# Graph attention on eight cores: totals by adding transfers, four low halves on GpSimd, six walls turned into masks

### What is the reference?

```python
def _l2norm(v):
    return v / jnp.maximum(jnp.sqrt(jnp.sum(v * v, axis=-1, keepdims=True)), 1e-8)

h = jnp.maximum(_layernorm(x, axis=-1), 0.0)          # x: 4096 x 128
cos = _l2norm(h) @ _l2norm(y).T                       # y: 4096 x 128
P = softmax(cos + (1.0 - adj) * -1e10, axis=-1)       # adj: 4096 x 4096, 0 or 1
out = x + 0.5 * (P @ y) + 0.5 * h
```

### Which lines change?

Six tiles (18, 22, 24, 26, 28, 30) are masked by VectorE instead of walled, which takes six matmuls from TensorE and six `absent` tiles from GpSimd. The low halves of v of batches 3, 5, 6 and 7 go from VectorE (one instruction each) to GpSimd (two each), and ScalarE makes the high halves of the later batches up to three steps earlier. The eight additions by which GpSimd summed y are replaced: a plain transfer copies half of y (16 tiles, 1.05 MB) within SBUF, and three transfers that add, issued by GpSimd, fold 16 + 16 tiles, 8 + 8 and 4 + 4; GpSimd adds the last four tiles. The scale of the second half of y comes earlier in GpSimd's order.

```diff
-WALL_TILES = (6, 7, 8, 9, 10, 11, 12, 14, 15, 17, 18, 20, 22, 24, 26, 28, 30)
+WALL_TILES = (6, 7, 8, 9, 10, 11, 12, 14, 15, 17, 20)
+POOL_V = (3, 5, 6, 7)
+V_HI_STEPS = {5: 1, 9: 2, 12: 3, 17: 4, 19: 5, 22: 6, 26: 7}
+V_LO_STEPS = {9: 2, 17: 4}
...
+        scaled_y = sb("scaled_y", [P, BATCH, D])
...
-        y_fold = sb("y_fold", [P, BATCH, D])
+        y_fold = sb("y_fold", [P, MT // 2, D])
...
             for k in range(6, MT // ADJ_STEPS):
                 load_adj(k)
+            for i in range(4):
+                sp.wait_ge(y_landed[i], 16)
+            sp.dma_start(y_fold[:], y_sb[:, 0:MT // 2, :]).then_inc(fold_copied, 16)
...
-            def fold(b):
-                pool.wait_ge(folded, b + 1)
-                pool.tensor_tensor(y_fold[:], y_fold[:], batch(y_sb, b), ALU.add).then_inc(folded, 1)
+            def v_low(b):
+
+                done = POOL_V.index(b)
+                pool.wait_ge(v_hi_done, b + 2)
+                if done > 0:
+                    pool.wait_ge(v_low_done, done)
+                pool.tensor_scalar(scaled_y[:], batch(y_sb, b), scale_of(b * BATCH), 0.0, ALU.mult,
+                                   ALU.add).then_inc(scaled_done, 1)
+                pool.wait_ge(scaled_done, done + 1)
+                pool.tensor_tensor(batch(v, b)[:, :, D + 1:VW], scaled_y[:], batch(v, b)[:, :, 0:D],
+                                   ALU.subtract).then_inc(v_low_done, 1)
+
+            def fold_second_half():
+
+                pool.wait_ge(fold_copied, 16)
+                pool.wait_ge(y_landed[4], 16)
+                pool.dma_start(y_fold[:], y_sb[:, MT // 2:MT, :], accum_op=ALU.add).then_inc(fold_added, 16)
+
+            def fold_dma(half, done):
+
+                pool.wait_ge(fold_added, 16 * done)
+                pool.dma_start(y_fold[:, 0:half, :], y_fold[:, half:2 * half, :],
+                               accum_op=ALU.add).then_inc(fold_added, 16)
...
             absences(15)
-            fold(0)
+            v_low(3)
             absences(17)
-            fold(1)
+            scale(1)
             y_scales(6)
             to_unit(6)
-            absences(18)
-            scale(1)
+            to_unit(7)
             absences(20)
-            fold(2)
-            to_unit(7)
-            absences(22)
-            fold(3)
-            fold(4)
-            absences(24)
-            fold(5)
-            absences(26)
-            fold(6)
-            fold(7)
-            absences(28)
+            fold_second_half()
+            v_low(5)
+            fold_dma(8, 1)
+            v_low(6)
+            fold_dma(4, 2)
             pool.wait_ge(var_done, 1)
             pool.tensor_tensor(half_rstd[:], var4[:], neg_half[:, 0:NT], ALU.pow).then_inc(half_rstd_done, 1)
-            absences(30)
-
-            half, folds = BATCH, BATCHES + 1
+            v_low(7)
+            pool.wait_ge(fold_added, 48)
+            half, folds = BATCH, 0
...
-                if s % BATCH == 1:
-                    if s - 1 == EARLY_TILES:
+                if s in V_HI_STEPS:
+                    b = V_HI_STEPS[s]
+                    if b * BATCH == EARLY_TILES:
                         act.wait_ge(y_scale_done, 2)
-                    v_hi(s - 1, s - 1 + BATCH)
+                    v_hi(b * BATCH, (b + 1) * BATCH)
...
-                if s % BATCH == 1 and s > BATCH + 1:
-                    v_lo(s - 1, s - 1 + BATCH, s // BATCH + 2)
+                if s in V_LO_STEPS:
+                    b = V_LO_STEPS[s]
+                    v_lo(b * BATCH, (b + 1) * BATCH, b + 2)
...
-                elif t == 1 or t % BATCH == 0:
-                    pe.wait_ge(v_ready, t // BATCH + 2)
+                elif t == 1:
+                    pe.wait_ge(v_ready, 2)
+                elif t % BATCH == 0 and t // BATCH in POOL_V:
+                    pe.wait_ge(v_low_done, POOL_V.index(t // BATCH) + 1)
+                elif t % BATCH == 0:
+                    pe.wait_ge(v_ready, t // BATCH + 2 - len([b for b in POOL_V if b < t // BATCH]))
```

More of the change, by code:

```diff
@@ L158, in build @@
         v_hi_done, v_ready = sem("v_hi_done"), sem("v_ready")
+        scaled_done, v_low_done = sem("scaled_done"), sem("v_low_done")
         ratio_done, summed_early, rescaled = sem("ratio_done"), sem("summed_early"), sem("rescaled")
         folded, total_done = sem("folded"), sem("total_done")
+        fold_copied, fold_added = sem("fold_copied"), sem("fold_added")
         total_spread, tiny_row_done = sem("total_spread"), sem("tiny_row_done")
@@ L229, in _ @@
             pool.memset(tiny[:], TINY).then_inc(consts_ready, 1)
-            pool.memset(y_fold[:], 0.0).then_inc(folded, 1)
             pool.memset(y_total[:, D:ACC_W], float(M // P)).then_inc(consts_ready, 1)
@@ L289, in _ @@
             absences(15)
-            fold(0)
+            v_low(3)
             absences(17)
-            fold(1)
+            scale(1)
             y_scales(6)
             to_unit(6)
-            absences(18)
-            scale(1)
+            to_unit(7)
             absences(20)
-            fold(2)
-            to_unit(7)
-            absences(22)
-            fold(3)
-            fold(4)
-            absences(24)
-            fold(5)
-            absences(26)
-            fold(6)
-            fold(7)
-            absences(28)
+            fold_second_half()
[3 more added lines that the diff above has]
+            fold_dma(4, 2)
             pool.wait_ge(var_done, 1)
             pool.tensor_tensor(half_rstd[:], var4[:], neg_half[:, 0:NT], ALU.pow).then_inc(half_rstd_done, 1)
-            absences(30)
-            half, folds = BATCH, BATCHES + 1
+            v_low(7)
+            pool.wait_ge(fold_added, 48)
+            half, folds = BATCH, 0
             while half > 1:
                 half //= 2
-                pool.wait_ge(folded, folds)
+                if folds > 0:
+                    pool.wait_ge(folded, folds)
                 pool.tensor_tensor(y_fold[:, 0:half, :], y_fold[:, 0:half, :], y_fold[:, half:2 * half, :],
```

### Where does the old version spend its time?

How to read it: one execution, slowest core, us unless ns; L and a number is a source line. 1 busy time by engine, 2 the same in 40 slices (tenths; PEclk the granted TensorE clock), 3 DMA queues, 4 the chain that set the end, 5 groups by cost and what they waited for, 6 DMA issues and landing times.

```text
span 67.5 us, 1625 instructions; the slowest of 8 cores (66.9 to 67.5 us)
## 1 busy us (share of the span) xinstructions
PE 57.7 (86%) x552; PEld 39.3 (58%) x552; DVE 55.8 (83%) x135; ACT 53.2 (79%) x137; POOL 47.8 (71%) x65
## 2 busy tenths in 40 slices
PE   0069979979999999999996999999999999999500
PEld 0023434526677777787763776877686667798400
DVE  0067689899998999989998599999989999997650
ACT  5119679997799999998679799499999999973100
POOL 5901966797849449999999999999999998000020
PEclk9999999999999999999999999999999999999996
DMA  0696899999999899999997300000000000000003
GB/s 0 230 244 108 149 193 315 352 394 352 403 374 253 253 309 355 340 333 345 352 318 294 143 0 0 0 10 0 0 0 0 0 0 10 0 0 0 0 22 138
DMA packets 3608, 11.11 MB, mean 165 GB/s; under 512 B 400, under 2 KB 656, under 8 KB 3600
## 3 DMA queue, kind: packets, MB, share of 16 engines
q1 hardware_dynamic: 3600, 11.01, 51.4%
HBM read 10.75 MB, written 0.26 MB: 163 GB/s over the span
## 4 chain that ended last, share of the span: by engine, by line
PE 50%; ACT 21%; DVE 14%; issue 5%; DMA 5%; DVEq 1%
PE sums L668 7%; PE sums L670 7%; PE sums L671 7%; PE scores L686 6%; PE scores L637 6%; ACT squares_y L339 6%; ACT scores L354 6%; PE scores L643 5%; PE scores L640 5%; DMA x_sb<-x 5%; ACT w_hi L365 4%; DVE scores L497 3%; DVE w_lo L504 3%; PE turned L679 3%; PE scores L647 3%
## 5 line engine op out<-in xcount | busy, mean ns | idle before, releaser
L668 PE MATMUL sums<-v,w_hi 128*128 128x129 f16 x128 | 23.4, 220 | 0.3 <-DVE sums L488 0.3
L670 PE MATMUL sums<-v,w_hi 128*128 128x128 f16 x128 | 23.5, 222 | 0.0
L671 PE MATMUL sums<-v,w_lo 128*128 128x129 f16 x128 | 23.4, 218 | 0.0
L504 DVE SCALAR_TENSOR_TENSOR w_lo<-scores,w_hi 128x512 f16<-128x512 f32 x32 | 21.9, 683 | 1.3 <-ACT w_hi L365 0.6
L365 ACT ACTIVATE w_hi<-scores 128x512 f16<-128x512 f32 x32 | 19.1, 598 | 1.4 <-DVE scores L497 1.3
L354 ACT ACTIVATE scores<-scores 128x512 f32<-128x512 f32 x32 | 19.2, 599 | 0.0
L668 PEld LDWEIGHTS sums<-v,w_hi 128*128 128x128 f16 x128 | 12.4, 96 | 3.1 <-issue 0.5
L670 PEld LDWEIGHTS sums<-v,w_hi 128*128 128x128 f16 x128 | 12.4, 97 | 2.7
L637 PE MATMUL scores<-xt_hi,yt_hi 128*128 128x512 f16 x32 | 12.2, 380 | 1.0 <-DVE w_lo L504 0.7
L671 PEld LDWEIGHTS sums<-v,w_lo 128*128 128x128 f16 x128 | 12.7, 99 | 0.0
L257 POOL TENSOR_SCALAR absent<-adj 128x512 bf16<-128x512 f32 x17 | 11.4, 679 | 1.6 <-DMA adj<-adj_t 1.5
(11 more groups left out here) (83 smaller groups left out, 77.9 us busy)
## 6 DMA issues: line engine op xcount, KB each, us to landing
adj<-adj_t SPq DMA_DIRECT2D x15, 512.0 KB, 16.9
y_sb<-y SPq DMA_DIRECT2D x3, 512.0 KB, 10.6
y_sb<-y SPq DMA_DIRECT2D x2, 256.0 KB, 4.5
adj<-adj_t SPq DMA_DIRECT2D x2, 256.0 KB, 9.3
x_sb<-x SPq DMA_DIRECT2D x1, 256.0 KB, 3.1
out<-result SPq DMA_DIRECT2D x2, 128.0 KB, 1.8
```

Source lines behind the costliest of these rows:

```text
L504: dve.scalar_tensor_tensor(w_lo[:, t % W_SLOTS, :], weights_of(t), PSCALE, w_hi[:, t % W_SLOTS, :], ALU.mult, ALU.subtract).then_inc(lo_re ...
L668: pe.matmul(bank[:, o:o + ACC_W], hi, high, start=(t == 0 and j % PER_BANK == 0), stop=False, skip_group_check=True)
L670: pe.matmul(bank[:, o:o + D], hi, low, start=False, stop=False, skip_group_check=True)
L671: return pe.matmul(bank[:, o:o + ACC_W], lo, high, start=False, stop=(t == MT - 1), skip_group_check=True)
```

### How fast was the old version?

| what | before |
|---|---|
| time, median of 3 runs | 69.44 us (69.38 to 69.54) |
| profiled execution, its own time | 69.23 us |
| its span | 67.5 us |
| TensorE matmul busy | 57.7 us (86%) |
| VectorE busy | 55.8 us (83%) |
| ScalarE busy | 53.2 us (79%) |
| GpSimd busy | 47.8 us (71%) |
| chain that ended last, by engine | PE 50%, ACT 21%, DVE 14%, issue 5%, DMA 5% |
| rate of the loads where they are dense | 340 to 400 GB/s, until about 38 us |

### Faster or slower?

New time over old: 1.0195, so slower.

The changed kernel is slower: 71.45 us, median of 4 runs (70.82 to 72.0), against 69.49 us before (69.38 to 69.79); the ratio is 1.0195, 95% interval 1.0137 to 1.0253. The profiled execution took 70.82 us with a span of 69.0 us (69.23 and 67.5 before).

A forecast was written before the change was run, and what follows sets the result against it. From about 36 us TensorE's matmuls were taken to set the time, with VectorE barely keeping up. 69.44 - 1.3 (walls) - 0.5 (low half of batch 3) + 0.6 (waits) = 68.2 us, between 67.2 and 70.4 us.

The forecast's parts named there:

- the size of the transfers: Adding transfers on GpSimd's queue: 1.05 MB at 350 GB/s is 3 us; three sums end near 55 us, totals near 58 us.
- The way to the other side: GpSimd's first adding transfer takes 8 us, totals come 3 us late, TensorE held at tiles 28 and 29: 70.6 us; slower 0.30.
- Second step that failed: VectorE, nearly every tile after 18: load grows about 0.4 us on 55.8 of 67.5 us busy; keeps up, but barely.
- The walls: TensorE's chain from about 36 us: six walls removed (tiles 18, 22, 24, 26, 28, 30) at 0.22 us each, 1.3 us off.
- The low half of batch 3: On the chain at 33.64 us; moved away from VectorE, it is worth up to 0.5 us.
- The 0.6 us for waits: Loss of 0.6 us for TensorE's waits around when it takes the totals and for tile 20's wall.

### Why was the prediction wrong?

The prediction was 68.2 us, a gain of 1.3 us by six walls less and 0.5 us by a low half moved off the chain, less 0.6 us of waits. The measured ratio is 1.0195 (1.0137 to 1.0253): slower.

**The main cause: the totals come too late, because a transfer that adds is slow.** The step that failed was the size of the transfers. It took 1.05 MB at the 350 GB/s of the loads from HBM, 3 us, and put the end of three sums near 55 us and the totals near 58 us. The three adding transfers landed 8.6, 4.6 and 3.3 us after their issue, one behind the other, and the totals were ready at 61.8 us, when TensorE at tile 29 already waited for them. With the transfers left out (the totals are then of four tiles only, so this is no way to keep the gain) the values of tile 31 began 46.53 us after those of tile 0, with them 47.56, and the ratio to before was 1.0042 in place of 1.0195. With the same transfers as plain copies (4.95, 3.3 and 2.4 us, medians of the eight cores) it was 1.0048, and the totals began 4.1 us earlier, in time: the adding is what made them too late. The way to the other side that the prediction named, a first adding transfer of 8 us that holds TensorE at tiles 28 and 29 for 70.6 us, is what happened; a slower kernel got a chance of 0.30. The estimate behind the 3 us had no row of such a transfer, and the 55 us did not follow from it alone: a copy from 38 us on and three transfers of 1.05, 0.52 and 0.26 MB, one behind the other at 350 GB/s, would end near 46 us, by estimate. Measured on the slowest core, GpSimd had the copy at 42.5 us, and the third adding transfer landed near 59.6 us.

The Trainium skill, page "DMA: Bandwidth & Descriptors", section "Anatomy of one DMA — SWDGE (gpsimd) path", fits a transfer issued by GpSimd as 2.0 us plus its bytes over 436 GB/s. For 1.05 MB that is 4.4 us, as an estimate. Within SBUF the plain copies came near it, with 4.7 to 5.1 us on seven cores and 6.4 us on the slowest; the adding transfers, with 7.3 to 9.4 us, did not, and the measurements decide.

**Of the two ways in which this holds TensorE, the totals are the larger.** The low half of batch 7 stood in GpSimd's queue behind the wait for the second transfer and cost tile 28 a wait of 0.83 us. With the low halves of batches 6 and 7 put ahead of the second and third transfer that wait was gone and the kernel still had a ratio of 1.0155 (1.0105 to 1.0205).

**Second step that failed: VectorE does not keep up at the end.** The prediction expected it to keep up, barely, and compared loads over the whole span (0.4 us more on 55.8 of 67.5 us). But from tile 21 on five masks came and only three low halves of v left. Each tile there has a mask and a low half of the weights, 0.60 us from start to start, and 1.20 us is more than the 0.69 us that TensorE needs for the values of a tile once no scores are left. So what TensorE wins is given back at tiles 29 and 30. Without the transfers the kernel was 0.85 us ahead at tile 27 and 0.08 us at tile 31. One mask turned back into a wall (tile 30) brought tile 31 forward by 0.45 us, though TensorE then has 0.2 us more to do; of this 0.15 us was left at the end of the span. All six turned back left tile 31 within 0.10 us.

**The walls.** Six at 0.22 us were counted as 1.3 us. At tile 27 they were worth 0.66 us, at the end nothing, by the same comparison. Before tile 15 the wall of tile 18 vanishes in a wait that both kernels have: 23.52 against 23.30 us at tile 14, then 25.57 in both.

**The low half of batch 3.** Taken as up to 0.5 us. At tile 12 the changed kernel is 0.60 us ahead, before any removed wall acts, and so is every variant of it. That part of the sum was right at this place, though no run separates the low half from the scale and the high halves that came earlier with it. Little of it got through: of 0.81 us at tile 14 the wait for tile 20's wall left 0.18 at tile 15.

**The 0.6 us for waits.** Tile 20's wall does wait for GpSimd: the step from tile 14 to 15 took 2.27 us in place of 1.65. With that absent tile made two normalizations earlier (and no adding transfers) the step was 1.57 us, all later tiles came 0.70 us earlier, the end of the span 0.49 us, and the ratio was 0.9933 (0.9893 to 0.9972). This term was right for tile 20 alone; the waits at tiles 28 and 29 were not in it.

**What stays open.** Without the transfers the run of values from tile 0 to 31 is as long as before, yet the ratio is 1.0042. Part of the difference lies behind the start of tile 31: its second half began 0.63 us after its first in the kernels that mask tile 30, and 0.34 us after it in those that wall it, and from the first values to the end of the span it was 51.44 us in place of 51.33. Another part lies ahead of tile 0: its values started at 15.60 to 16.20 us on the eight cores before, and at 15.44 to 16.71 without the transfers; the slowest core sets the time. On the two late cores (16.59 and 16.71 us) one of VectorE's squares was stretched, as told below. The slowest core of the changed kernel's profile shows the same (a square of 0.97 us, values from 16.71 us), and none of the eight before. All this was read from the traces, not tried by a run; nor is it known why a tile 31 that comes earlier with tile 30 walled brings the end forward so little.

### What carries over to other kernels?

A transfer that adds is to be priced by a transfer that adds, and a chain of them by its sum, before an engine's in-order queue is made to wait for each. When work moves between two engines that are both near full, compare them in the stage where it moves, the last tiles above all: there one engine has already run out of other work, and whatever is added to the other sets the end. A side product that one late instruction needs, such as the totals here, is as critical as the main stream once it comes later than that instruction.

### What was not expected of the hardware?

An adding transfer within SBUF took three quarters longer than a plain copy of 1024 KB, and two fifths longer for the smaller ones: 8.65 against 4.95 us for 1024 KB, 4.6 against 3.3 for 512 KB, 3.3 against 2.4 for 256 KB, medians of the eight cores, all issued by GpSimd, each with nothing else on its queue. A single core can mislead here: the plain copy of 1024 KB took 6.4 us on the slowest core and at most 5.1 us on every other.

An instruction of VectorE can be held for most of one of GpSimd. Without the transfers, on the slowest core, VectorE's timeline:

```profile
11.40 0.28 DVE L457 CUSTOM_DVE_ANT_0 squares_y<-y_sb 128x128 f32<-128x128 f32 x1
...
11.61 1.12 DVE L457 CUSTOM_DVE_ANT_0 squares_y<-y_sb 128x128 f32<-128x128 f32 x1
```

and GpSimd's:

```profile
11.45 1.14 POOL L254 TENSOR_TENSOR unit_y<-y_sb,unit_scale_y 128x512 f32<-128x512 f32 x1
```

The same instruction takes 0.28 us and then 1.12 us; the long one ends 0.14 us after GpSimd's multiplication does. The Trainium skill, page "SBUF — State Buffer", section "SBUF: two separate sides", says that the two engines share a pair of ports under an exclusive lock, which an instruction of VectorE with two inputs in SBUF needs against one of GpSimd that reads SBUF; these two rows agree with that. So do the other profiles: at this point a square was stretched to 0.97 to 1.18 us on seven cores, in five of the eight kernels, and on each of them GpSimd's multiplication had begun before the square. On one core of the kernel with tile 20's absent tile made earlier the square began 0.06 us before the multiplication; there it kept its 0.29 us, and the multiplication took 1.13 us in place of 1.04.
